# Cross attention with P divided by its sums ahead of its turn and the value product made turned, together with another setup and an eighth expert buffer

**Profile.** The page is one execution under the profiler, slowest core; times in us unless marked ns, Lnnn a source line. Parts: engine busy times, 40 slices in busy tenths (PEclk is TensorE's granted clock), DMA queues, the critical chain, the costliest instruction groups (busy, mean ns, idle before and its releaser), DMA issues.

```text
span 482.8 us, 11222 instructions
## 1 busy us (share of the span) xinstructions
PE 418.9 (87%) x4287; PEld 350.9 (73%) x4287; DVE 291.8 (60%) x813; ACT 151.3 (31%) x287; POOL 173.7 (36%) x239
## 2 busy tenths in 40 slices
PE   1758999999999999999999998987769978879764
PEld 0535877878788788788887887776558766668653
DVE  0278356359869868678698693565586533435327
ACT  1012235344345254444352452422032311222000
POOL 4001002020262460551633615425603765666720
PEclk9979599999999999999999998989979988889897
DMA  8930794000010100104500137107255999980056
GB/s 262 332 73 2 296 402 155 23 1 3 34 35 1 59 6 22 43 0 138 189 0 22 29 123 262 44 21 284 91 173 195 369 378 377 377 303 16 2 188 247
DMA packets 45794, 67.34 MB, mean 139 GB/s; under 512 B 8521, under 2 KB 40281, under 8 KB 44736
## 3 DMA queue, kind: packets, MB, share of 16 engines
q1 hardware_dynamic: 38560, 57.72, 34.7%
q0 software_dynamic: 5632, 8.43, 5.1%
q10 hardware_dynamic: 1568, 0.73, 0.7%
HBM read 48.70 MB, written 22.07 MB: 147 GB/s over the span
## 4 chain that ended last, share of the span: by engine, by line
PE 51%; DVE 19%; SPq 8%; issue 8%; DMA 6%; POOL 4%; ACT 2%; ACTq 1%; POOLq 0%; DVEq 0%
PE ps L1190 9%; SPq L458 6%; PE ps L1350 6%; PE ps L1311 6%; PE ps L1366 3%; PE ps L1411 3%; PE ps L1285 3%; PE ps L1333 3%; POOL token_results L619 3%; DVE x_max L752 3%; PE ps L1466 2%; PE ps L1273 2%; PE ps L1456 2%; DVE pool_b L755 2%; DMA xpT<-expert_tokens 2%
## 5 line engine op out<-in xcount | busy, mean ns | idle before, releaser
L557 POOL TENSOR_TENSOR rstd<-rstd,half_neg 128x1 f32<-128x1 f32 x8 | 4.5, 560 | 130.6 <-DVE rstd L682 130.6
L752 DVE TENSOR_REDUCE x_max<-ps 128x8 f32<-128x1024 f32 x16 | 19.6, 1224 | 28.1 <-PE ps L1311 28.1
L599 POOL DMA_INDIRECT row_of_slot<-row_now,slot_now x32 | 32.2, 1006 | 8.6 <-issue 8.5
L1456 PE MATMUL ps<-xT,big 128*128 128x256 f32 x128 | 32.5, 412 | 1.7 <-DVE OT L986 1.7
L1333 PEld LDWEIGHTS ps<-kv_nat,xpT 128*128 128x128 f32 x256 | 31.7, 205 | 1.5 <-issue 1.5
L1333 PE MATMUL ps<-kv_nat,xpT 128*128 128x65 f32 x256 | 32.6, 290 | 0.1
L590 POOL DMA_INDIRECT expert_tokens<-rn,slot_now x28 | 29.8, 1064 | 7.9 <-issue 7.9
L1084 ACT ACTIVATE pool_b<-pool_b 128x1024 f32<-128x1024 f32 x16 | 16.9, 1057 | 45.0 <-DVE pool_b L755 45.0
L1456 PEld LDWEIGHTS ps<-xT,big 128*128 128x128 f32 x128 | 26.2, 208 | 5.9 <-issue 1.9
L1350 PE MATMUL ps<-pool_a,OT 128*128 128x256 f32 x128 | 29.5, 384 | 0.0
L1350 PEld LDWEIGHTS ps<-pool_a,OT 128*128 128x128 f32 x128 | 24.0, 193 | 3.2 <-ACT OT L1096 0.2
(11 more groups left out here) (270 smaller groups left out, 1017.1 us busy)
## 6 DMA issues: line engine op xcount, KB each, us to landing
expert_tokens<-big SPq DMA_DIRECT2D x8, 1024.0 KB, 9.4
big<-in_experts_dram SPq DMA_DIRECT2D x3, 1536.0 KB
big<-in_experts_dram SPq DMA_DIRECT2D x24, 192.0 KB
xpT<-expert_tokens SPq DMA_DIRECT2D x8, 512.0 KB
early<-in_ctx_dram SPq DMA_DIRECT2D x8, 256.0 KB, 2.8
big<-in_w_o_dram SPq DMA_DIRECT2D x1, 2048.0 KB
QTn<-expert_tokens SPq DMA_DIRECT2D x4, 512.0 KB, 6.4
ON<-expert_tokens SPq DMA_DIRECT2D x4, 512.0 KB, 8.5
```

Of the source, the lines that this page charges most:

```text
L599: g.indirect_dma_start(out=row_table, out_offset=bass.IndirectOffsetOnAxis(ap=slot_now[:, j:j + 1], axis=0), in_=row_now[:, j:j + 1], in_o ...
L752: v.tensor_reduce(x_max[:, b, :], s, AX.X, ALU.max).then_inc(S[f"x_mx{b}"], 1)
L1456: last = m.matmul(bank(2 * part + k)[:, 2 * P * n:2 * P * n + 2 * P], w[:, k, c, P * n:P * n + P], xT[:, c, 2 * v:2 * v + 2, :], start=(c ...
```

**Timings so far.**

| what | before |
|---|---|
| median of 3 runs (lowest to highest) | 485.62 us (485.35 to 487.57) |
| the profiled execution's own time | 484.57 us |
| its span | 482.8 us |
| TensorE (PE) busy | 418.9 us, 87% |
| VectorE (DVE) busy | 291.8 us, 60% |
| ScalarE (ACT) busy | 151.3 us, 31% |
| GpSimd (POOL) busy | 173.7 us, 36% |
| share of the chain that ended last | PE 51%, DVE 19%, SP's queue 8%, issue 8%, DMA 6%, POOL 4% |
| 0 to 36 us: PE busy | 18.1 us |
| 36 to 60 us: PE busy, granted clock | 20.52 us, 0.79 |
| 380 to 420 us: PE busy, DMA rate | 32.3 us, 374 to 375 GB/s |
| TensorE's first wait for the turned key weights ends | 14.0 us |

**Computes.**

```python
def _layernorm(x, axis=-1, eps=1e-05):
    m = jnp.mean(x, axis=axis, keepdims=True)
    v = jnp.var(x, axis=axis, keepdims=True)
    return (x - m) / jnp.sqrt(v + eps)
...
    def _L0_xattn_ref(q, kv, seg_id, W_kvc, W_dq, W_uq, W_qr, W_uk, W_kr, W_uv, W_o):
        H, HD = (16, 128)
        KVC, QC, R = (64, 96, 64)
        LOOKBACK = 8
...
        kv_c = kv @ W_kvc
        q_c = q @ W_dq
        q_nope = (q_c @ W_uq).reshape(b, lq, H, HD).transpose(0, 2, 1, 3)
        q_rope = (q_c @ W_qr).reshape(b, lq, H, R).transpose(0, 2, 1, 3)
        k_nope = (kv_c @ W_uk).reshape(b, lk, H, HD)
        v = (kv_c @ W_uv).reshape(b, lk, H, HD)
        k_rope = kv_c @ W_kr
        q_rope = _rope(q_rope, lq)
        k_rope = _rope(k_rope, lk)
        scale = 1.0 / np.sqrt(HD + R).astype(np.float32)
        scores = (jnp.einsum('bhqd,bkhd->bhqk', q_nope, k_nope) + jnp.einsum('bhqr,bkr->bhqk', q_rope, k_rope)) * scale
        k_ids = jnp.arange(lk)[None, None, :]
        qs = seg_id[:, :, None]
        good = (k_ids <= qs) & (k_ids >= qs - LOOKBACK)
        scores = jnp.where(good[:, None, :, :], scores, NEG)
        attn = jax.nn.softmax(scores, axis=-1)
        out = jnp.einsum('bhqk,bkhd->bqhd', attn, v).reshape(b, lq, H * HD)
        return out @ W_o
...
    x = x + _L0_xattn_ref(_layernorm(x, axis=-1), ctx_2048, itok_BxS_0_1023, ...)
    x = x + _L0_attn_ref(_layernorm(x, axis=-1), ...)   # causal self attention, 16 heads of 16
    x = x + _L0_ffn_ref(_layernorm(x, axis=-1), ...)    # 64 experts, top 4 of each token, and 2 shared ones
    return x
```

**Change tried.**

- Cross attention: P is divided by its sums before it is turned. For the first sequence of a tile (b = 0) VectorE takes the negative maximum, and ScalarE makes eight exponentials out of PSUM, with the maximum as bias and the sum accumulated; for b = 1 VectorE subtracts, ScalarE exponentiates in two halves, and VectorE sums. VectorE then takes reciprocals and multiplies P in quarters. The scale of the scores moves to the queries' compressed form.
- The value product has the keys' values (64 columns) as stationary operand and the turned P as moving one (512 columns), once for each half of the partitions: it comes out turned, goes straight to OT, and the division of ON and its turn by TensorE are gone.
- ORDER is another one.
- Setup: the weights of keys and queries are loaded in another order and form, on other queues; the masks are made by GpSimd instead of VectorE, as is the block of zeros; ScalarE instead of VectorE copies the query and key weight product.
- Expert weights have an eighth buffer, the memory of the queries, and other tiles serve as buffers of the experts' inputs and results.

```diff
...
-WBUF = 7
+WBUF = 8
...
-ORDER = [("x", 1), ("y", 18), ("a", 0), ("x", 2), ("x", 3), ("c", 1), ("x", 4), ("a", 0.5), ("x", 6), ("x", 7.5),
-         ("b", 1), ("x", 6.5), ("x", 5), ("x", 8), ("b", 2), ("a", 1), ("x", 7), ("x", 9), ("x", 9.5), ("b", 3),
-         ("a", 2), ("c", 2), ("s", 0), ("a", 3), ("x", 10), ("s", 1), ("b", 4), ("x", 11), ("s", 2), ("x", 12.5),
-         ("a", 4), ("a", 4.5), ("x", 12), ("b", 5), ("b", 6), ("s", 3), ("x", 14), ("b", 6.5), ("a", 4.6), ("x", 13),
-         ("x", 15), ("b", 7), ("a", 4.7), ("a", 5), ("x", 17), ("b", 7.5), ("b", 9), ("x", 16), ("a", 6)]
+ORDER = [("x", 1), ("y", 18), ("b", 1), ("a", 0), ("c", 1), ("x", 2), ("a", 0.5), ("x", 3), ("x", 4), ("b", 2),
+         ("x", 6), ("x", 5), ("x", 6.5), ("x", 7.5), ("a", 1), ("x", 7), ("x", 8), ("x", 9), ("a", 2), ("s", 0),
+         ("x", 9.5), ("a", 3), ("s", 1), ("b", 3), ("x", 10), ("x", 11), ("a", 4.5), ("b", 4), ("s", 2), ("x", 10.6),
+         ("x", 11.5), ("a", 4.7), ("a", 4.6), ("a", 4), ("b", 5), ("x", 10.7), ("x", 11.6), ("x", 11.7), ("s", 3),
+         ("c", 2), ("b", 6), ("x", 12), ("b", 6.5), ("x", 16), ("x", 13), ("x", 14), ("a", 5), ("b", 7), ("x", 15),
+         ("b", 7.5), ("x", 10.5), ("x", 17), ("b", 9), ("a", 6)]
...
-        QR = sb("QR", [P, H, R])
-        QTn, QTr = (sb(n, [P, HPAIR, P]) for n in ("QTn", "QTr"))
+        queries = sb("queries", [P, WQ])
+        QTn, QTr = (queries[:, 1024 * n:1024 * n + 1024].rearrange("p (h q) -> p h q", h=HPAIR) for n in range(2))
+        QR = queries[:, 2048:3072].rearrange("p (h r) -> p h r", h=H)
...
-        kv_nat = sb("kv_nat", [P, BT, KVC + 1])
+        kv_nat = sb("kv_nat", [P, BT, KVC])
...
+        x_sum = sb("x_sum", [P, BT, HPAIR])
...
-        ON = sb("ON", [P, BT, HPAIR, KVC])
-        OT = sb("OT", [P, H // 4, 2, BT, LQ])
+        OT = sb("OT", [P, HPAIR, BT, LQ])
+        fourth = sb("fourth", [P, 1024])
...
-            pool_c[:, :], pool_d[:, 0:WQ], early[:, :])]
+            pool_c[:, :], pool_d[:, 0:WQ], early[:, :], queries[:, :])]
...
-            return ([(bk[(j // 2) * KVC:(j // 2 + 1) * KVC, (j % 2 ^ g // 2) * D:(j % 2 ^ g // 2) * D + D],
+            return ([(bk[(j % 2 ^ g // 2) * KVC:(j % 2 ^ g // 2) * KVC + KVC, j // 2 * D:(j // 2 + 1) * D],
...
+            sp.dma_start(w_dq_sb[:, :, :], w_dq.rearrange("(p c) n -> p c n", c=DC)).then_inc(ld_w2, 16)
+            sp.dma_start(w_qr_sb[:, :], w_qr).then_inc(ld_w2, 16)
+            sp.dma_start(rope_q_sb[:, :, :], rope_q).then_inc(ld_small, 16)
             sp.dma_start(st_uqT, w_uqT).then_inc(ld_w1, 16)
             sp.dma_start(st_kuvT[:, 0, :, :], w_ukuvT[:, 0, :, :]).then_inc(ld_w1, 16)
-            sp.dma_start(w_qr_sb[:, :], w_qr).then_inc(ld_w1, 16)
...
             load_own(6)
+            load_own(7)
...
+            def band_masks():
+                pool.wait_ge(ld_seg, 16)
+                g.tensor_copy(seg_f[:, :], seg_i[:, :]).then_inc(masks, 1)
+                pool.wait_ge(masks, 1)
+                dist = xp[:, 0, :, :].rearrange("p h k -> p (h k)").rearrange("p (t k) -> p t k", t=NT)
+                dist2 = fourth[:, :].rearrange("p (t k) -> p t k", t=NT)
+                g.tensor_tensor(dist, key_iota[:, :].unsqueeze(1).to_broadcast([P, NT, LK]),
+                                seg_f[:, :].unsqueeze(2).to_broadcast([P, NT, LK]), ALU.subtract).then_inc(masks, 1)
+                pool.wait_ge(masks, 2)
+                g.tensor_scalar(dist2, dist, 0.0, NEG, ALU.is_gt, ALU.mult).then_inc(masks, 1)
+                pool.wait_ge(masks, 3)
+                g.tensor_scalar(dist, dist, float(-LOOKBACK), NEG, ALU.is_lt, ALU.mult).then_inc(masks, 1)
+                pool.wait_ge(masks, 4)
+                g.tensor_tensor(neg_mask[:, :, 0, :], dist, dist2, ALU.add).then_inc(masks, 1)
+
...
+            def s_zeros(n):
+                if n == 1:
+                    x_rstds(1)
+                if n == 3:
+                    pool.wait_ge(su_ev, SETUP)
+                    g.memset(zeros, 0.0).then_inc(su_ev, 1)
...
             def turned_key_weights():
-                dve.wait_ge(ld_w2, 80)
+                dve.wait_ge(ld_kv, 48)
+                v.tensor_copy(w_kvc_sb[:, :, 1, :], w_kvc_sb[:, :, 0, :]).then_inc(key_weights, 1)
                 upper, lower = slice(0, KVC), slice(KVC, P)
...
-            def band_masks():
-                dve.wait_ge(ld_small, 64)
-                dve.wait_ge(consts, 13)
...
-                v.tensor_tensor(dist, key_iota[:, :].unsqueeze(1).to_broadcast([P, NT, LK]),
-                                seg_f[:, :].unsqueeze(2).to_broadcast([P, NT, LK]), ALU.subtract).then_inc(masks, 1)
...
-                    v.memset(zeros, 0.0).then_inc(su_ev, 1)
...
-                if isinstance(t, int) and t == 0:
-                    for g in range(4):
-                        keep(g, form_uqk(g))
-                    band_masks()
...
-            def x_soft(t, b):
-                s = ps[:, 2 * b:2 * b + 2, :].rearrange("p a (h k) -> p (a h) k", k=LK)
+            def x_less(t, b):
+
                 done(dve, f"x_s{b}_pe", t)
-                v.tensor_reduce(x_max[:, b, :], s, AX.X, ALU.max).then_inc(S[f"x_mx{b}"], 1)
-                done(dve, f"x_mx{b}", t)
-                done(dve, f"x_ph{b}_pe", t - 1)
-                v.tensor_tensor(xp[:, b, :, :], s, x_max[:, b, :].unsqueeze(2).to_broadcast([P, HPAIR, LK]),
-                                ALU.subtract).then_inc(S[f"x_sub{b}"], 1)
-
-            def x_on(t, b):
-                banks = ((1, 4), (0, 2))[b]
-                done(dve, f"x_o{b}_pe", t)
-                for n, k in enumerate(banks):
-                    o = bank(k)[:, 0:4 * (KVC + 1)].rearrange("p (h c) -> p h c", h=4)
-                    v.reciprocal(x_rec[:, b, 4 * n:4 * n + 4], o[:, :, KVC]).then_inc(S[f"x_rec{b}"], 1)
-                dve.wait_ge(S[f"x_rec{b}"], 2 * t + 2)
-                done(dve, f"x_ot{b}_pe", t - 1)
-                for n, k in enumerate(banks):
-                    o = bank(k)[:, 0:4 * (KVC + 1)].rearrange("p (h c) -> p h c", h=4)
-                    last = v.tensor_tensor(ON[:, b, 4 * n:4 * n + 4, :], o[:, :, 0:KVC],
-                                           x_rec[:, b, 4 * n:4 * n + 4].unsqueeze(2).to_broadcast([P, 4, KVC]), ALU.mult)
-                last.then_inc(S[f"x_on{b}"], 1)
+                if not isinstance(t, int) or t > 0:
+                    dve.wait_ge(S[f"x_exp{b}"], 2 * t)
+                if b == 1:
+                    x_subtract(t)
+                    return
+                for a in range(2):
+                    v.tensor_reduce(x_max[:, b, 4 * a:4 * a + 4], bank(2 * b + a).rearrange("p (h k) -> p h k", k=LK),
+                                    AX.X, ALU.max, negate=True).then_inc(S[f"x_mx{b}"], 1)
+
+            def x_subtract(t):
+                for a in range(2):
+                    v.tensor_reduce(x_max[:, 1, 4 * a:4 * a + 4], bank(2 + a).rearrange("p (h k) -> p h k", k=LK),
+                                    AX.X, ALU.max).then_inc(S["x_mx1"], 1)
+                done(dve, "x_ph1_pe", t - 1)
+                for a in range(2):
+                    heads = slice(4 * a, 4 * a + 4)
+                    dve.wait_ge(S["x_mx1"], 2 * t + a + 1)
+                    v.tensor_tensor(xp[:, 1, heads, :], bank(2 + a).rearrange("p (h k) -> p h k", k=LK),
+                                    x_max[:, 1, heads].unsqueeze(2).to_broadcast([P, 4, LK]),
+                                    ALU.subtract).then_inc(S["x_sub1"], 1)
+
+            def x_divide(t, b, a):
+                heads = slice(4 * a, 4 * a + 4)
+                dve.wait_ge(S[f"x_exp{b}"], 2 * t + a + 1)
+                if b == 1:
+                    v.tensor_reduce(x_sum[:, 1, heads], xp[:, 1, heads, :], AX.X, ALU.add).then_inc(S["x_sum1"], 1)
+                    dve.wait_ge(S["x_sum1"], 2 * t + a + 1)
+                v.reciprocal(x_rec[:, b, heads], x_sum[:, b, heads]).then_inc(S[f"x_rec{b}"], 1)
+                dve.wait_ge(S[f"x_rec{b}"], 2 * t + a + 1)
+                v.tensor_tensor(xp[:, b, heads, :], xp[:, b, heads, :],
+                                x_rec[:, b, heads].unsqueeze(2).to_broadcast([P, 4, LK]), ALU.mult).then_inc(S[f"x_p{b}"], 1)
...
                 ("x", 6): x_kr, ("x", 7.5): lambda t: x_rope(t, 0), ("x", 8): lambda t: x_rope(t, 1), ("a", 4.5): a_soft, ("a", 4.6): a_less_max,
-                ("x", 10): lambda t: x_soft(t, 0), ("x", 11): lambda t: x_soft(t, 1),
-                ("x", 13): lambda t: x_on(t, 0), ("a", 6): a_on,
-                ("x", 15): lambda t: x_on(t, 1), ("b", 2): a_res, ("y", 18): x_res, ("b", 3): r_norm, ("b", 6): lambda t: r_choose(t, 0), ("b", 6.5): lambda t: r_choose(t, 1),
+                ("x", 10): lambda t: x_less(t, 0), ("x", 11): lambda t: x_less(t, 1),
+                ("x", 10.6): lambda t: x_divide(t, 0, 0), ("x", 10.7): lambda t: x_divide(t, 0, 1),
+                ("x", 11.6): lambda t: x_divide(t, 1, 0), ("x", 11.7): lambda t: x_divide(t, 1, 1), ("a", 6): a_on,
```

(99 more changed lines are left out.)

41 lines of the change are left out of this document (19 added, 22 removed).

**Outcome.** Run time went up by 3.2%.

The kernel after takes 501.36 us (median of four runs, 499.7 to 502.63) against 485.49 us for the kernel before beside it: 1.032 times as long, 95% interval 1.027 to 1.037. The forecast was 472.5 us.

A forecast was written before the change was run, and what follows sets the result against it. TensorE was taken to bound the cross attention pipeline. Gains of 8.4 + 3.5 + 1 + 2 = 15 us, less 2 us for divisions TensorE waits for, gave 472.5 us; range 463 to 481 us, faster 0.92.

The forecast's parts named there:

- about 1.5 us more a tile, which fits into its idle time: Cross attention: VectorE gains four multiplications and a sum, loses ON products and one subtraction; the extra 1.5 us fits its idle time.
- 2 us in all for divisions that TensorE waits for: Cross attention: deduction of 2 us from the 15 us gain, because TensorE now waits for divisions.
- The strongest way to a slower kernel: Each transposition of P waits 2.5 us a tile in VectorE's queue, GpSimd's masks also late: 491 us; slower 0.04.
- TensorE's savings: Cross attention pipeline: 8.4 us over eight tiles, all from ON's turning; no gain from the value product.
- the turning of the divided product (ON): Cross attention: TensorE's turning of ON goes entirely, saving 1.05 us a tile, 8.4 us over eight.
- The value product: Cross attention: turned form needs eight passes of 512 columns, 3.5 to 4.3 us a tile against 3.75: no gain.
- What counts there is TensorE work taken out, as long as no new wait appears: Cross attention pipeline over eight token tiles: TensorE is the bound, busy 35.46 of 36 us, VectorE 28.50.
- The setup: Before the first rotation: masks on GpSimd leave the chain, 3 to 4 us; key weights landing earlier bring 1 us.
- The eighth buffer: Expert weights: fetches 1.5 MB ahead of the stretch of full transfers at 375 GB/s, 4 us of transfer, 2 counted.

**Why the prediction was wrong.**

**The main cause.** The new arithmetic puts more work of VectorE into a stretch of each pass in which TensorE then has to wait for it. In each pass of the loop there is a section from the second sequence's scores to self attention's value product. VectorE's list of work in it (maximum and subtraction, self attention's maximum and subtraction, the routing's choice, and now reciprocals, divisions and sums) grew from 7.5 to 12.3 us without a gap. TensorE's own work there is less, about 10.6 us at full clock (a section of 13.2 us with 2.6 us of waits, in the run without divisions). The section grew from 13.1 to 17.6 us, which is nearly the whole difference of a pass (32.9 us before, 37.5 after). From the scores of tile 1 to those of self attention in tile 7 that came to 32.3 us, of which a start 14 us earlier gave back less than half.

Three variants of the kernel after show it. With another list of steps the section takes 15.4 us and the kernel 491.62 us. With the same list, and the divisions and sums left out, it takes 13.2 us and the kernel 468.72 us, 0.965 of the time before; the eight small exponentials and the new value product were still there, so it is not these that cost the time. With the same list and the divisions made, but TensorE turning the undivided P, it again takes 15.4 us: what counts is how much VectorE has to do there, and not only that TensorE waits for the divided P. (That kernel as a whole took 508.82 us, since its clock fell at a worse place.)

So of the 4.5 us that the section lost, 2.2 come with the divisions' and sums' work under the better list. The other 2.2 are half clock and order. With TensorE's waits of the kernel after filled by constant turns the clock stays up and the section takes 15.9 us, 1.7 less than 17.6; the better list without filling gives 15.4, but it keeps the clock mostly up too (0.95 to 1.00), so what the order gives apart from the clock isn't separated.

**The step that failed: "about 1.5 us more a tile, which fits into its idle time".** The sum itself was near: over a whole pass VectorE's busy time grew by 1.8 us (25.5 to 27.3). What failed is "fits". VectorE's idle time was read as an average, 7.5 of 36 us. It lies elsewhere: in the kernel before VectorE waits 3.5 us ahead of the first maximum and has no gap after the second scores. In the section behind the scores the increase is 4.8 us and not 1.5, because most of what went (the division of the value product, before at 151.3 us) stood at the end of the list, where TensorE did not wait for it in the loop, and what came (sums, reciprocals, four multiplications of P) stands ahead of work that TensorE needs. A balance over the tile hid that. The term of the sum that should have held it, 2 us in all for divisions that TensorE waits for, is 18.9 us in the profile, without the half clock behind these waits.

**The half clock.** It was not in the forecast. The kernel before keeps 1.00 in the loop. In the kernel after the granted clock is 1.00 up to 143 us. TensorE then stands still for 1.29 us, and within this wait the clock falls to 0.50, where it stays until 153 us, through a second wait of 1.02 us; so it goes in every pass. A value product takes 1.97 us there and 1.09 us at full clock. The Trainium skill (TensorE: Matmul & The Clock Gate, A second HAM failure mode: psum-queue depth-cycling) describes a bf16 kernel whose clock swings between these two levels because of short idle times between groups of matmuls. This trace agrees on the swing, with single waits of 1.3 us at most, though the waits here are for VectorE and ScalarE. Filling the waits with constant turns priced it: 1.7 us a pass.

**"The strongest way to a slower kernel".** The prediction named a mechanism near the right one, the turn of P behind a maximum, exponentials and a division in VectorE's queue. It priced it at 2.5 us a tile and 491 us, tied it to masks that come late (the first scores came 5.9 us earlier), and gave it a chance of 0.04. A pass became 4.6 us longer, net of what TensorE saved. The queue was named but not laid out against the timeline: not only the division, but everything behind it in the queue came later.

**TensorE's savings.** That the turning of the divided product (ON) goes held. The value product was sized wrongly, at 3.5 to 4.3 us a tile as before: the price was taken from a product of the same 512 columns whose stationary operand has 128 columns, with its instructions one behind the other. The new product has two with 64 stationary columns for each sequence, which write the two halves of the partitions, and they run side by side: together 1.09 us, or 2.2 us a tile, 1.6 us less than the 3.75 before. The records show it. Four instructions (two for each product) of 592 to 662 ns each fit into 1.09 us:

```profile
L1366 PE MATMUL ps<-xpT,kv_nat x4: 592/626/662, 153.4 to 153.9; 128*64 128x512 f32 x4
```

The savings were thus larger than forecast, 1.05 and 1.6 us a tile, and worth nothing in the loop: the kernel without any division has a pass of 33.1 us, no shorter than the 32.9 before, because TensorE there waits 0.8 us for each of three copies of ScalarE, 2.6 us of waits in the section in all. "What counts there is TensorE work taken out, as long as no new wait appears" was right in its condition, and the condition failed.

**The queues.** With the order of the kernel after, P turned undivided and only the divisions made aside, TensorE still waited 3.87 us, for a copy in ScalarE's queue behind self attention's exponential, and the kernel took 494.91 us. The Trainium skill (TensorE: Matmul & The Clock Gate, Architectural detail: the array is 16× 32×32, not 1× 128×128) has it that ScalarE and VectorE take their instructions strictly in order; this run agrees. Taking away one wait therefore moved it to the next instruction behind the same VectorE chain.

**The setup.** Forecast 4.5 us; the first scores come 5.9 us earlier (29.5 against 35.4). The size is near, but partly by luck, for the mechanism differs. The masks did not leave the chain: GpSimd makes them from 10.4 to 22.6 us, and they are still what the first scores wait for. The first product with the key weights comes 6 us earlier (8.1 against 14.1 us) and not 1. And it holds only together with the new list: the new setup in the kernel before, with the old list, has ScalarE's copies 14.6 us behind the masks and the first scores at 36.7 us. Not foreseen at all are 8.1 us more between the scores of tile 0 and those of tile 1. In that first pass the kernel before runs at 0.50 to 0.70 of the clock from 48 to 60 us and its value product takes 6.35 us; the kernel after stays at 1.00 there. With the new setup on the old attention, and ScalarE's copies put ahead of the masks, the first scores come at 30.8 us, but the scores of tile 1 only at 73.2, as before; so these 8.1 us belong to the new attention with its list (the new list on the old attention was not tried).

**The eighth buffer.** Forecast 2 us, none seen: behind self attention's scores of tile 7 both kernels take 176 us. In the other runs the same stretch takes 175.8 to 182.0 us with eight buffers, 175.9 and 180.9 with seven. The stretch with full transfers (374 to 376 GB/s) ends sooner, 163 instead of 237 GB/s in its last 20 us, but TensorE waits 14.5 us for token blocks where it waited 10.2. What holds the tail was not tried.

**What to carry to other kernels.**

Idle time of an engine counts only where the new work stands: lay the new instructions into one pass of the timeline, between the wait that starts the section and the one that ends it, and compare that engine's work there with the bottleneck's own. Work moved from behind a critical step to ahead of it can cost its full length there even if the engine's total hardly changes. And a wait of little more than a microsecond brought the bottleneck's clock down here for 10 us, so a new short wait is to be priced with the half clock that may follow it.

**What the runs showed of the hardware.**

- Two float32 products with 64 stationary and 512 moving columns, written to the two halves of the partitions, ran side by side: their four instructions took 592 to 662 ns each, started in pairs (two at 153.40 us, two at 153.90) and took 1.09 us together. One product with 128 stationary and 512 moving columns was two instructions of 592 and 595 ns, started 0.43 us apart, 1.02 us together (at 166.72 us). A narrower stationary operand did not make an instruction shorter; the pairing about halved the price of a product.
- TensorE's granted clock fell from 1.00 to 0.50 within a wait of 1.29 us and was back at 1.00 some 10 us later. With constant turns in three places, which left waits of 0.73, 0.94, 0.44 and 1.04 us there, it stayed at 1.00. In the kernel with the divisions aside and one wait of 2.0 us at the end of the section it fell behind that wait, into work without gaps, and a pass took 37.9 us instead of the 35.5 of the same list with the divisions on TensorE's path.
- An exponential of 128x128 with an accumulated sum took ScalarE 0.34 us from one to the next, with an instruction of its own of 0.2 us that reads the sum (starts at 138.32, 138.68, 139.02 us): eight of them 2.8 us, against 1.06 us for one exponential of 128x1024.
